# Sums of squares of K and Q: one pass of four column groups per pair of heads, in place of eight separate products

### What does this kernel compute?

```python
x = x + attention(layernorm(x), w_q, w_k, w_v, w_o)   # causal, 16 heads of 64
x = x + ffn(layernorm(x), rail_maker, rail_up_proj, w_cproj)
# x is (16, 2048, 1024) f32
# attention: probs = softmax(q @ k.T / 8 + causal mask); out = (probs @ v) @ w_o
# ffn: y = x per rail (64 rails of 16) @ rail_maker; z = y @ rail_up_proj
#      out = gelu(z) @ w_cproj.T
```

### What does the change do?

The eight units NK0 to NK3 and NQ0 to NQ3 of a pair become two, NK0 and NQ0, with four products each. Product j takes block j of the squares and writes to partitions 32j to 32j+31 of one bank, by way of its own group of 32 TensorE columns; the indicator is padded from 2 to 32 columns. The squares of a whole pair's K and Q have a buffer of 2048 columns each. VectorE takes one maximum over 512 columns for all 128 partitions, multiplies it into a 128x4 pattern, and a new unit NX, one fp32 product over 128 partitions, brings the maxima to two partitions. The order of the units is another: all K and Q first, then V0, NK0, NQ0, V1, NX0, V2, V3, BC0. The four products of an NK or NQ unit are kept in one step.

```diff
-UNIT_MM = {"K": 8, "Q": 8, "V": 32, "NK": 1, "NQ": 1, "BC": 2, ...}
-UNIT_COST = {"K": 4, "Q": 4, "V": 1.3, "NK": 4, "NQ": 4, "BC": 1, ...}
+UNIT_MM = {"K": 8, "Q": 8, "V": 32, "NK": 4, "NQ": 4, "NX": 1, "BC": 2, ...}
+UNIT_COST = {"K": 4, "Q": 4, "V": 1.3, "NK": 2, "NQ": 2, "NX": 1, "BC": 1, ...}
 def pair_units(s, p):
-    names = ["K0", "Q0", "K1", "Q1", "NK0", "NQ0", "V0", "K2", "Q2", "NK1", "NQ1", "V1",
-             "K3", "Q3", "NK2", "NQ2", "V2", "NK3", "NQ3", "V3"]
-    return [(nm[:-1], s, p, int(nm[-1])) for nm in names] + [("BC", s, p, 0)]
+    names = ["K0", "Q0", "K1", "Q1", "K2", "Q2", "K3", "Q3", "V0", "NK0", "NQ0", "V1", "NX0", "V2", "V3", "BC0"]
+    return [(nm[:-1], s, p, int(nm[-1])) for nm in names]
 def plan(s):
     if s == 0:
-        names = ["K0", "Q0", "V0", "K1", "Q1", "NK0", "NQ0", "V1", "K2", "Q2", "NK1", "NQ1", "V2",
-                 "K3", "Q3", "NK2", "NQ2", "NK3", "NQ3", "V3"]
+        names = ["K0", "Q0", "V0", "K1", "Q1", "V1", "K2", "Q2", "V2", "K3", "Q3", "NK0", "NQ0", "V3", "NX0"]
...
-            while done / total >= upto and t < NST - 1:
+            while done / total >= upto and t < NST - 1 and (j == 0 or u[0] not in ("NK", "NQ")):
...
+    for g in range(4):                              # grp: 128x6
+        grp_np[32 * g:32 * g + 2, g] = 1.0
+        grp_np[32 * g, 4] = 1.0
+        grp_np[32 * g + 1, 5] = 1.0
...
 # TensorE
             elif kind in ("NK", "NQ"):
-                nn = n * 8 + 2 * i + (kind == "NQ")
-                pe.wait_ge(sq_ev, nn + 1)
-                mm = pe.matmul(ps[0:2, :], ind[:], sq[nn % 2][:], start=True, stop=True)
+                if j == 0:
+                    pe.wait_ge(sq_ev, 8 * n + 7 + (kind == "NQ"))
+                mm = pe.matmul(ps[32 * j:32 * j + 32, :], ind[:], sq[kind[1]][:, 512 * j:512 * j + 512],
+                               start=True, stop=True, tile_position=(0, 32 * j))
+            elif kind == "NX":
+                pe.wait_ge(sp_ev, 2 * n + 2)
+                mm = pe.matmul(ps[0:2, 0:8], grp[:, 4:6], spread[:], start=True, stop=True)
 # VectorE
             elif kind in ("NK", "NQ"):
                 wait_unit_mm(dve, u)
-                col = i + 4 * (kind == "NK")
-                dve.reduce_max(nmx[:, col:col + 1], ps[0:2, :], axis=AX.X).then_inc(out, 1)
-                if kind == "NQ" and i == 3:
-                    dve.reduce_max(kmx[:], nmx[:, 4:8], axis=AX.X).then_inc(km_ev, 1)
...
+                dve.reduce_max(gmx[:, q:q + 1], ps, axis=AX.X).then_inc(out, 1)
+                if n > 0:
+                    wait_unit_mm(dve, ("NX", (n - 1) // NPAIR, (n - 1) % NPAIR, 0))
+                wait_unit_out(dve, u)
+                dve.tensor_scalar(spread[:, 4 * q:4 * q + 4], grp[:, 0:4], gmx[:, q:q + 1], None,
+                                  ALU.mult).then_inc(sp_ev, 1)
+            elif kind == "NX":
+                wait_unit_mm(dve, u)
+                dve.tensor_copy(nmx[:], ps[0:2, 0:8]).then_inc(out, 1)
+                wait_unit_out(dve, u)
+                dve.reduce_max(kmx[:], nmx[:, 0:4], axis=AX.X).then_inc(km_ev, 1)
+                dve.wait_ge(km_ev, n + 1)
+                dve.tensor_scalar(pr[:], nmx[:, 4:8], kmx[:, 0:1], 1e-18,
+                                  ALU.mult, ALU.max).then_inc(pr_ev, 1)
 # GpSimd
             wait_unit_out(gp, u)
-            if nn >= 2:
-                n2, r2 = divmod(nn - 2, 8)
-                wait_unit_mm(gp, ("NQ" if r2 % 2 else "NK", n2 // NPAIR, n2 % NPAIR, r2 // 2))
+            if i == 0 and n > 0:
+                wait_unit_mm(gp, ("N" + kind, (n - 1) // NPAIR, (n - 1) % NPAIR, 0))
-            gp.tensor_tensor(sq[nn % 2][:], src, src, ALU.mult).then_inc(sq_ev, 1)
+            gp.tensor_tensor(sq[kind][:, 512 * i:512 * i + 512], src, src, ALU.mult).then_inc(sq_ev, 1)
```

More of the change, by code:

```diff
@@ L46 @@
 O_CONST = 208896
-UNIT_MM = {"K": 8, "Q": 8, "V": 32, "NK": 1, "NQ": 1, "BC": 2, "RL": 16, "M": 8, "E": 8, "O": 8}
-UNIT_COST = {"K": 4, "Q": 4, "V": 1.3, "NK": 4, "NQ": 4, "BC": 1, "RL": 1, "M": 4, "E": 4, "O": 4}
+UNIT_MM = {"K": 8, "Q": 8, "V": 32, "NK": 4, "NQ": 4, "NX": 1, "BC": 2, "RL": 16, "M": 8, "E": 8, "O": 8}
+UNIT_COST = {"K": 4, "Q": 4, "V": 1.3, "NK": 2, "NQ": 2, "NX": 1, "BC": 1, "RL": 1, "M": 4, "E": 4, "O": 4}
 def pair_units(s, p):
-    names = ["K0", "Q0", "K1", "Q1", "NK0", "NQ0", "V0", "K2", "Q2", "NK1", "NQ1", "V1",
-             "K3", "Q3", "NK2", "NQ2", "V2", "NK3", "NQ3", "V3"]
-    return [(nm[:-1], s, p, int(nm[-1])) for nm in names] + [("BC", s, p, 0)]
+    names = ["K0", "Q0", "K1", "Q1", "K2", "Q2", "K3", "Q3", "V0", "NK0", "NQ0", "V1", "NX0", "V2", "V3", "BC0"]
+    return [(nm[:-1], s, p, int(nm[-1])) for nm in names]
 def plan(s):
@@ L154, in build_program @@
     onesm_np = np.full((128, 128), 1.0 / 1024.0, dtype=ml_dtypes.bfloat16)
-    ind_np = np.zeros((128, 2), dtype=ml_dtypes.bfloat16)
+    ind_np = np.zeros((128, 32), dtype=ml_dtypes.bfloat16)
     ind_np[0:64, 0] = 1.0
@@ L160, in build_program @@
     sel_np[1, 128:256] = 1.0
+    grp_np = np.zeros((128, 6), dtype=np.float32)
+    for g in range(4):
+        grp_np[32 * g:32 * g + 2, g] = 1.0
+        grp_np[32 * g, 4] = 1.0
+        grp_np[32 * g + 1, 5] = 1.0
+    h_grp = nc.inline_tensor(grp_np, name="c_grp")
     h_mask = nc.inline_tensor(mask_np.reshape(128, 256), name="c_mask")
@@ L193, in build_program @@
     wv = sb("wv", [128, 1024], BF16, O_W + 4096)
-    sq = [sb("sq%d" % i, [128, 512], BF16, O_W + 6144 + 1024 * i) for i in range(2)]
+    sq = {"K": sb("sqk", [128, 2048], BF16, O_XC), "Q": sb("sqq", [128, 2048], BF16, O_XC + 4096)}
     rails = sb("rails", [128, 4096], BF16, O_W)
@@ L201, in build_program @@
     onesm = sb("onesm", [128, 128], BF16, O_CONST + 512)
-    ind = sb("ind", [128, 2], BF16, O_CONST + 768)
+    ind = sb("ind", [128, 32], BF16, O_CONST + 2080)
+    grp = sb("grp", [128, 6], F32, O_CONST + 2144)
+    spread = sb("spread", [128, 8], F32, O_CONST + 2176)
+    gmx = sb("gmx", [128, 2], F32, O_CONST + 2208)
     crow = sb("crow", [128, 4], F32, O_CONST + 800)
@@ L248, in build_program @@
     sq_ev = sem("sq_ev")
+    sp_ev = sem("sp_ev")
     km_ev = sem("km_ev")
@@ L520, in first_sums @@
             mm.then_inc(n_sqr, 1)
-        pe.wait_ge(consts_in, 64)
+        pe.wait_ge(consts_in, 80)
         for s in range(2):
@@ L716, in scalar @@
                         unit(u)
-                    if p < 7 and (("V", s, p + 1, 3), 16) in by_step[it]:
+                    if p < 7 and (("V", s, p + 1, 3), 0) in by_step[it]:
                         bound(s, p + 1)
@@ L796, in unit @@
             elif kind in ("NK", "NQ"):
+                q = kind == "NQ"
                 wait_unit_mm(dve, u)
-                col = i + 4 * (kind == "NK")
-                dve.reduce_max(nmx[:, col:col + 1], ps[0:2, :], axis=AX.X).then_inc(out, 1)
-                if kind == "NQ" and i == 3:
-                    wait_unit_out(dve, ("NK", s, p, 3))
-                    wait_unit_out(dve, ("NQ", s, p, 3))
-                    dve.reduce_max(kmx[:], nmx[:, 4:8], axis=AX.X).then_inc(km_ev, 1)
-                    dve.wait_ge(km_ev, n + 1)
-                    dve.tensor_scalar(pr[:], nmx[:, 0:4], kmx[:, 0:1], 1e-18,
-                                      ALU.mult, ALU.max).then_inc(pr_ev, 1)
+                dve.reduce_max(gmx[:, q:q + 1], ps, axis=AX.X).then_inc(out, 1)
[12 more added lines that the diff above has]
+                                  ALU.mult, ALU.max).then_inc(pr_ev, 1)
             elif kind == "BC":
@@ L872, in vector @@
         dve.memset(crow[:, 0:1], 1e-5).then_inc(crow_set, 1)
-        dve.wait_ge(consts_in, 64)
+        dve.wait_ge(consts_in, 80)
         first_norm(0)
@@ L925, in square @@
             kind, s, p, i = u
-            nn = (s * NPAIR + p) * 8 + 2 * i + (kind == "Q")
+            n = s * NPAIR + p
             wait_unit_out(gp, u)
-            if nn >= 2:
-                n2, r2 = divmod(nn - 2, 8)
-                wait_unit_mm(gp, ("NQ" if r2 % 2 else "NK", n2 // NPAIR, n2 % NPAIR, r2 // 2))
+            if i == 0 and n > 0:
+                wait_unit_mm(gp, ("N" + kind, (n - 1) // NPAIR, (n - 1) % NPAIR, 0))
             src = (ks if kind == "K" else qs)[slot(s, p)][:, 512 * i:512 * i + 512]
-            gp.tensor_tensor(sq[nn % 2][:], src, src, ALU.mult).then_inc(sq_ev, 1)
+            gp.tensor_tensor(sq[kind][:, 512 * i:512 * i + 512], src, src, ALU.mult).then_inc(sq_ev, 1)
         def unit(u):
@@ L1012, in sync @@
     def sync(sy):
-        for dst, src in [(onesm, h_onesm), (mask2, h_mask), (ind, h_ind), (sel, h_sel)]:
+        for dst, src in [(onesm, h_onesm), (mask2, h_mask), (ind, h_ind), (sel, h_sel), (grp, h_grp)]:
             sy.dma_start(dst[:], src.ap()).then_inc(consts_in, 16)
```

### Where does the old version spend its time?

One profiled execution on the slowest core, in us unless ns is written; L12 is line 12 of the kernel. 1 busy time (PEld: TensorE's weight loads), 2 busy tenths in 40 slices (PEclk: granted clock), 3 DMA queues, 4 the chain that ended last, 5 costly groups with the idle time before them and its releaser, 6 DMA issues.

```text
span 3136.4 us, 44593 instructions; the slowest of 8 cores (3130.7 to 3136.4 us)
## 1 busy us (share of the span) xinstructions
PE 2986.3 (95%) x15936; PEld 1257.8 (40%) x15936; DVE 1510.0 (48%) x2465; ACT 1432.1 (46%) x1973; POOL 288.7 (9%) x307
## 2 busy tenths in 40 slices
PE   5889999999999999999999999999999999999999
PEld 2433333333443444444443333333344444444444
DVE  5556556564454443333335655656633333333333
ACT  5578888552223322222217888875322222222222
POOL 2322222000000000000012222210000000000000
PEclk9999999999999999999999999999999999999999
DMA  4687767302212120010071001011010100100102
GB/s 119 88 108 85 86 87 115 61 27 80 95 41 81 68 68 27 28 54 28 28 217 29 11 13 20 11 41 54 1 54 27 54 28 27 54 28 28 54 28 108
DMA packets 41412, 177.28 MB, mean 57 GB/s; under 512 B 4274, under 2 KB 4404, under 8 KB 35252
## 3 DMA queue, kind: packets, MB, share of 16 engines
q0 software_dynamic: 8560, 49.55, 12.8%
q1 hardware_dynamic: 32644, 124.89, 11.4%
HBM read 206.15 MB, written 53.48 MB: 83 GB/s over the span
## 4 chain that ended last, share of the span: by engine, by line
PE 86%; DVE 5%; issue 3%; ACT 3%; DMA 1%; POOL 0%; DVEq 0%; SPq 0%; POOLq 0%; ACTq 0%
PE psA L579 36%; PE psF L579 18%; PE psF L382 8%; PE psA L466 8%; PE psS L439 6%; PE psF L388 4%; PE psF L412 3%; PE psS L488 2%; PE psF L393 1%; DMA stg<-xt 1%; ACT pt L644 1%; PE psF L503 1%; DVE stg L775 1%; DVE ln L869 1%; DVE xbuf L906 1%
## 5 line engine op out<-in xcount | busy, mean ns | idle before, releaser
L579 PE MATMUL psA<-hT,wff 128*128 128x512 bf16 x5472 | 1258.5, 380 | 3.7 <-DVE xbuf L906 3.7
L662 ACT ACTIVATE hT<-psS 128x2048 bf16<-128x2048 f32 x256 | 480.8, 1878 | 1282.9 <-PE psS L488 1282.8
L906 DVE TENSOR_TENSOR xbuf<-xbuf,psA 128x512 f32<-128x512 f32 x684 | 469.6, 688 | 717.2 <-PE psA L579 717.2
L644 ACT ACTIVATE pt<-psS,bias 128x512 bf16<-128x512 f32 (+3 forms) x1280 | 714.6, 629 | 158.9 <-PE psS L439 148.3
L579 PEld LDWEIGHTS psA<-hT,wff 128*128 128x128 bf16 x5472 | 522.8, 98 | 653.2 <-issue 52.2
L579 PE MATMUL psF<-hT,wff 128*128 128x512 bf16 x2720 | 646.7, 381 | 0.6 <-DVE xbuf L906 0.6
L906 DVE TENSOR_TENSOR xbuf<-xbuf,psF 128x512 f32<-128x512 f32 x340 | 233.8, 688 | 389.8 <-PE psF L579 389.8
L579 PEld LDWEIGHTS psF<-hT,wff 128*128 128x128 bf16 x2720 | 259.8, 98 | 323.1 <-issue 24.1
L466 PE MATMUL psA<-pt,vs 128*128 128x512 bf16 (+3 forms) x1280 | 335.8, 353 | 17.7 <-DVE pt L831 12.4
L439 PE MATMUL psS<-qs,ks 64*128 64x512 bf16 (+3 forms) x1280 | 231.7, 358 | 6.4 <-ACT pt L644 6.1
L844 DVE RECIPROCAL dt<-dt 128x128 f32<-128x128 f32 x256 | 226.9, 923 | 6.3 <-ACT dt L655 5.5
(11 more groups left out here) (73 smaller groups left out, 1290.7 us busy)
## 6 DMA issues: line engine op xcount, KB each, us to landing
wff<-wcpb SPq DMA_DIRECT2D x32, 2048.0 KB, 8.6
wcpb<-wcp POOLq DMA_DIRECT2D x16, 2048.0 KB, 21.4
xbuf<-xt SPq DMA_DIRECT2D x16, 1024.0 KB, 13.4
stg<-xt SPq DMA_DIRECT2D x64, 256.0 KB, 3.7
y<-xbuf SPq DMA_DIRECT2D x64, 256.0 KB, 2.1
wk<-wqkv POOLq DMA_DIRECT2D x16, 256.0 KB, 6.5
wq<-wqkv POOLq DMA_DIRECT2D x16, 256.0 KB, 7.4
wv<-wqkv POOLq DMA_DIRECT2D x16, 256.0 KB, 4.2
```

The source lines that it names most:

```text
L579: mm = pe.matmul(cbank(u * NCH + ec), wff_of(s, g)[:, 1024 * ec + 128 * f:1024 * ec + 128 * f + 128], hT[u % 2][:, 512 * f:512 * f + 512], ...
L644: ex = act.activation(pt[T % 4][:, 512 * hh + 512 - w:512 * hh + 512], psS[:, (T % 2) * 1024 + 512 * hh + 512 - w:(T % 2) * 1024 + 512 * h ...
L662: act.activation(hT[u % 2][:, 2048 * h:2048 * h + 2048], psS[:], AF.Gelu).then_inc(gelu, 1)
L906: dve.tensor_add(xx, xx, cbank(u * NCH + ec)).then_inc(c_add, 1)
```

### How fast was the old version?

| | |
|---|---|
| median of 3 runs | 3141.76 us |
| lowest of them | 3139.69 us |
| profiled execution | 3137.95 us, span 3136.4 us |
| TensorE (PE) busy | 2986.3 us, 95% |
| VectorE (DVE) busy | 1510.0 us, 48% |
| ScalarE (ACT) busy | 1432.1 us, 46% |
| GpSimd (POOL) busy | 288.7 us, 9% |
| granted TensorE clock, mean of the core | 0.988 |

### What was predicted before the run?

The prediction took TensorE as the attention stages' limit, ScalarE close behind. From 3141.8 us it took 29 for 14 pairs and 6 for the openings, added back 3 for the first opening's chain and 4 for ScalarE: 3114 us, range 3090 to 3138.

### Faster or slower?

The kernel now needs 1.4% less time.

The changed kernel takes 3091.16 us (median of 4 runs: 3088.10, 3091.13, 3091.19, 3114.41), against 3140.73 us for the kernel before (median of 4 runs: 3138.81, 3139.69, 3141.76, 3531.52). The medians differ by 49.6 us, 1.6%. By the runs in the chip's faster state (all but that of 3531.52 us) the ratio is 0.9862, 95% interval 0.9826 to 0.9898, that is 1.4%; the interval is wide because of the run of 3114.41 us, in which four cores had a granted clock of 0.97 to 0.98 instead of 0.98 to 0.99. The prediction said 3114, with 3090 to 3138 as its range.

A forecast was written before the change was run, and what follows sets the result against it.

The forecast's parts named there:

- What bounds the stage: Attention stages: TensorE is the limit, busy 66 of 70 us, ScalarE about 61, VectorE 44; time off TensorE shortens the run.
- the old 4.2 us: Steady pair before the change: eight products, each 0.31 us of delay plus 0.21 us of idle time; 58 us over 14 pairs.
- The new 2.1 us: Steady pair after the change: two groups of 0.45 us, 0.4 for the small product, 0.8 for waits; 2.1 us saved.
- Column groups running at once: New pair's products: four column groups assumed to run together, as rail products do on row groups, about 0.45 us a group.
- its way to the other side: Slower case: column groups run in sequence and new products wait 1.5 us more in every pair; about 3158 us.
- The figure of 1.24 us for a sequence: Slower case: four products of a group one after another, 4 x 0.31 us, nothing saved there.
- VectorE's lighter load: Each pair: VectorE loses six of eight maxima of 0.67 us; the sum has no separate term for it.
- ScalarE taking 4 us back: Attention stages: ScalarE, closer to its limit, may take back some 4 us of the saving.
- The openings: Two openings: about 6 us saved, less 3 because the first's chain from small product to bound has only itself to hide behind.
- the waits ahead of the stages: Kernel before: 20 us of the old products' idle time lie before the two attention stages.
- the prediction's 28 us: Whole kernel: saving from 3141.8 to 3113.8 us, from 29 over the pairs and 6 in openings, less 3 and 4.

### Why the prediction held, and where it was wrong

A unit is a small piece of TensorE's work whose result stays in one of two banks (`psF`) until another engine has read it out; the next unit but one needs the same bank. NK and NQ are the units that sum the squares of K and Q, and they follow each other as a couple. NX is the new unit with the small fp32 product. A pair of heads had four couples and now has one.

The main cause of the measured 49.6 us is that the sums of a pair are two units with one read-out each instead of eight, plus one small unit. With that merging alone undone and all else kept (squares of a whole pair, the small fp32 product, V units last), the kernel took 3145.8 us against 3091.2 us (1.0025 of the kernel before on the same chip, against 0.9862), its second attention stage 488.0 us against 466.7 us; before the change the stage took 485.5 us. So the merging carries all of the stage's 18.8 us, and the rest of the change costs about 2.5 us of it.

**What bounds the stage.** The prediction said that TensorE is the limit and that its time there shortens the run. That holds: the stages gave 17.0 and 18.8 us of core 1's 46.8, the last feed-forward stage 0.1. Without any squares, products and maxima the second stage takes 453.5 us, so the sums cost 4.57 us a pair before and 1.89 us after. The prediction had 4.2 and 2.1, and so a saving of 2.1 us a pair, where it was 2.69.

**The weak step: where the old 4.2 us came from.** The prediction added, for each of the eight products, the 0.31 us by which it delays the next instruction and the 0.21 us of waiting in front of it. As a total that is nearly right. It missed that the V unit behind two of the four couples starts 0.46 us behind NQ, not 0.31, because it waits for NK's maximum; that is 0.3 of the missing 0.4 us. And it took delay and wait for two separate costs, which they are not: products cut from 0.38 to 0.17 us saved 3.1 us of the second stage, not the 11.8 us by which their own time fell, because the waits grew. With an indicator padded to 128 columns, which takes 0.1 us off each side of a product, the stage was 2.5 us shorter. What holds the couple at its length is the alternation of two banks: NQ needs the bank of the unit before NK, whose copy takes 0.69 us on VectorE and is still running when NK, a short unit, is over; the unit behind NQ needs NK's bank, whose maximum stands behind that copy. A long unit covers the copy ahead of it; a short one can't. The new couple waits less (1.8 us in the stage in front of it, against 11.2), but the small product has the same fault: V2 waits for V1's copies, 6.2 us in the stage.

**The new 2.1 us came near in part by luck.** It was two groups of 0.45 us, 0.4 for the small product and 0.8 for waits. A group runs for 0.40 us but moves the next instruction by 0.63 us: the values' products start 0.86 us behind the four V products ahead of the group, which take 0.23 us of that. The small product runs for 0.2 us; the waits in front of NQ and of the V units are 8.0 us of the stage, 1.1 us a pair. That adds up to 2.6 us and not 1.89. The rest fits what the kernel without any sums shows: it has 4.6 us of the stage, 0.66 us a pair, more of idle time in front of scores and value products.

**Column groups running at once.** The prediction read from the rail products that four groups would run at once, and they do: 28 products take 2.8 us. But its way to the other side, 3158 us if they ran one after another and waited longer, was far off in the first part: with the four products at full width and in sequence the kernel took 3094.3 us. The figure of 1.24 us for a sequence came from products that stand alone with a narrow indicator; four full-width products move the next group 0.24 us back, not 0.8.

**VectorE's lighter load.** It was named and given no time. Eight units whose maxima were short kept 18.1 of the 21.3 us that eight units cost over two, so the maxima are the smaller part, some 3 us. Six maxima put back as idle work cost 6.6 us of the stage, part of it by their place ahead of the masks; how much belongs to load and how much to place stays open.

**ScalarE taking 4 us back.** It took nothing. TensorE's waits for exponentials in front of the scores are 3.0 us in the second stage before and after, while ScalarE's own waits for scores fall from 69.3 to 48.2 us. It still has slack.

**The openings.** The prediction gave 3 us net for both; they gave 7.2 us in the first and 3.7 in the second (with the feed-forward stage before it). In the first, nothing runs between the units, and VectorE's normalising products stand in front of the copies of Q: two products of the kernel before wait 11.9 and 8.3 us for Q's copy there, and all eight wait 22.3 us.

```profile
67.14 0.59 PE L393 MATMUL psF<-sq,ind 128*2 128x512 bf16 x1 [11.85 <-DVE qs L789]
...
86.33 0.58 PE L393 MATMUL psF<-sq,ind 128*2 128x512 bf16 x1 [8.31 <-DVE qs L789]
```

Not all of that is gained: K projections of the changed kernel wait 11.6 us for Q's copies there, 3.1 before. The same eight units put back gave 102.0 us against 94.4 us, and still 102.8 with short maxima, while idle maxima alone gave 94.6. So here too it is the units, not VectorE's work on them. The term was mis-sized because the waits ahead of the stages, which it put at 20 us, were noted and then not followed.

Put together, the prediction's 28 us and core 1's 46.8 differ by 7 us in the attention stages, 8 in the openings and 4 for ScalarE. The three point the same way, so the time came out near the lower edge of the range.

### What carries over to other kernels?

Where units share two banks in turn, count short units, not their work: here each couple let the copy of the unit ahead of it show, whether its products took 0.38 or 0.17 us. Merging them before making them faster is what paid; a bank of their own might do the same and was not tried. Time and wait in front of a short unit are then not two savings but one. And a group of products that runs at once on column groups pays for its entry and exit: it ran 0.63 us shorter than four full-width products in a row (0.40 against 1.03 us), and what followed came only 0.24 us sooner.

### What did the runs show of the hardware?

- A product with a 2- or 32-column indicator starts 0.32 us behind a full one and is followed 0.31 us behind its own start; padded to 128 columns, a product follows at 0.21 to 0.23 us and is followed at 0.22. In TensorEngine Tiling (Array Packing), under Key Properties, the Trainium skill says that a change of tiling mode, not of tile, drains TensorE; the 0.1 us on each side agrees. That the 2-column indicator of the kernel before, with no tile position given, behaves in the same way is shown by these runs.
- In TensorEngine Tiling (Array Packing), under PSUM Bottleneck, the Trainium skill says that tiling makes TensorE faster and not the read-out of its results. The trace agrees: four full-width products one after another, 14 us of products a stage against 5.6, cost only 2.7 us more, and the waits for VectorE's copies were the same, 1.8 and 6.2 us.
- A maximum over 2 x 512 elements takes VectorE 0.67 us, over 128 x 512 also 0.65 us, over 32 x 8 0.16 us: in these three its time goes by the elements in a partition. One maximum for all four groups costs what each of the eight did.
